# First sums, gate weights and first state of a recurrent stage prepared in the tail of the convolution stage

## The diff under test

In the convolutions' block, TensorE waits after its last sum for five of the seven `pair` chunks and then makes the sums of the recurrent stage's first two chunks tile by tile (`ahead_of`), with the last outer product and the three last transposes in between; the tiles of the sixth and seventh `pair` chunk come last. ScalarE copies the first of the two sums to SBUF at the end of the block. `V`, `U`, the first half of `H` and the biases are loaded in this block, into parts of `work` that the convolutions have finished with. The wait for the last stores moves from the end of the block to those that need it in the next. VectorE makes the inverse roots of a step's two norms (second norm of the chunk before, first norm of this one) in one chain (`both_scales`), and ScalarE copies the last convolution sum one step earlier (`summed`). The attention stage only gets another place for two small tiles.

```diff
@@ -45,7 +45,7 @@
 RAISE = 100000.0
 SPLIT = 70
 RP, RX = 3, 3
-WORK = 2 * NQ * CH + (RX + 2) * NQ * D
+WORK = 6584
 assert TABLE >= DUMP + LANE and TABLE >= (N + 3) * N and PAD_SRC * N < DUMP
 
 f32, f16, bf16, i32 = mybir.dt.float32, mybir.dt.float16, mybir.dt.bfloat16, mybir.dt.int32
@@ -132,10 +132,23 @@
             work = c.enter_context(nc.sbuf_tensor("work", [128, WORK], f32))
             attention(nc, sem, PS, x, aW, xhD, x1D, xh1D, A, trow[0:P], ident, identh, col, scat_sems, scatD, WT,
                       room, work, landed, split)
+            ahead = dict(bi=c.enter_context(nc.sbuf_tensor("bi2", [128, 6], f32)),
+                         bh=c.enter_context(nc.sbuf_tensor("bh2", [128, 6], f32)),
+                         bs=c.enter_context(nc.sbuf_tensor("bs2", [128, 4], f32)),
+                         V=work[:, 0:2 * GATES].rearrange("p (a g) -> p a g", a=2),
+                         U=work[:, 2 * GATES:4 * GATES].rearrange("p (a g) -> p a g", a=2))
+            for i, name in enumerate(("H", "aT", "HN")):
+                at = 4 * GATES + i * 2 * CH
+                ahead[name] = work[:, at:at + 2 * CH].rearrange("p (a n) -> p a n", a=2)
+            at = 4 * GATES + 6 * CH
+            ahead["stg"] = work[0:P, at:at + NQ * 128].bitcast(f16).rearrange("p (k a d) -> p k a d", a=2, d=128)
+            assert at + NQ * 128 <= WORK
+            ahead.update((n, sem("g_" + n)) for n in ("loaded", "V_in", "H_in", "agg_r", "aT_r", "bs_r"))
             feat = room[0:P].rearrange("p h n -> p (h n)").bitcast(f16).rearrange("p (t a d) -> p t a d", a=2, d=S2)
-            convolutions(nc, sem, PS, cW, cB, scat_sems, scatD, WT, x1D, x2D, hTD, xhTD, A, ident, identh, col, feat, work, landed, split)
-        recurrent(nc, sem, PS, bih, bhh, l0b, l1b, b1, b2, out, scat_sems, scatD, WT, VD, whhD, l0D, l1D, w12D, x2D, xhTD, hnD, hTD,
-                  big, A, ident, feat)
+            convolutions(nc, sem, PS, cW, cB, scat_sems, scatD, WT, x1D, x2D, hTD, xhTD, A, ident, identh, col, feat, work, landed, split,
+                         bih, bhh, VD, whhD, ahead)
+            recurrent(nc, sem, PS, l0b, l1b, b1, b2, out, scat_sems, scatD, WT, VD, l0D, l1D, w12D, x2D, xhTD, hnD, hTD,
+                      big, A, ident, feat, ahead)
 
 
 def pieces(big):
@@ -929,9 +942,11 @@
         mx = sb("mx", [P, 4, T])
         part = sb("part", [P, T, SC])
         den = sb("den", [P, T])
-        stats = sb("stats", [P, NQ, 6])
+        at = 2 * CH + TB + HB + D
+        stats = spare[0:P, at:at + 6 * NQ].rearrange("p (k n) -> p k n", n=6)
+        rs = spare[0:P, at + 6 * NQ:at + 10 * NQ].rearrange("p (i k) -> p i k", k=NQ)
+        assert at + 10 * NQ <= T * D
         mv = sb("mv", [P, NQ, 2])
-        rs = sb("rsa", [P, 4, NQ])
         far = sb("far", [P, 1])
         nhalf = sb("nhalf", [P, 1])
         oneh = sb("oneh", [P, 1], f16)
...
@@ -1346,6 +1362,9 @@
         (loaded, aT_r, o_r, y_r, rl_r, var_r, nb_r, n_r,
          x_r, chain, x1_in, x2_out, pair_r, tr_r, hs_r, hs_out0, hs_out1) = (sem("c_" + i) for i in names)
         hs_out = (hs_out0, hs_out1)
+        ahead["stores"] = (x2_out, hs_out0, hs_out1)
+        bi, bh, bs, V, U, H, aT2, first_loads, V_in, H_in, next_agg, next_aT, bs_r = (
+            ahead[n] for n in ("bi", "bh", "bs", "V", "U", "H", "aT", "loaded", "V_in", "H_in", "agg_r", "aT_r", "bs_r"))
         assert CL == 3
 
         S, B0 = CL * SC, (CL - 1) * SC
@@ -1377,14 +1396,19 @@
                     for to in (hTD[:, 0, ch * CH:ch * CH + w], xhTD[:, ch * CH:ch * CH + w]):
                         sp.dma_start(to, hs[:, ch % 2, 0:w]).then_inc(hs_out[ch % 2], 16)
                 for s in range(B0, S):
+                    if s == S - 2:
+                        sp.wait_ge(agg_r, S)
+                        sp.dma_start(V, VD[0].rearrange("p (a g) -> p a g", a=2)).then_inc(V_in, 16)
+                        sp.dma_start(U, whhD.rearrange("p (a g) -> p a g", a=2)).then_inc(first_loads, 16)
+                    if s == S - 1:
+                        sp.wait_ge(n_r, count(s, 0))
+                        sp.wait_ge(hs_out0, 64)
+                        sp.dma_start(H[:, 0, 0:CH], hTD[:, 0, 0:CH]).then_inc(H_in, 16)
                     rows_out(s)
                     if s >= B0 + 2:
                         turned_out(s - 2)
                 turned_out(S - 2)
                 turned_out(S - 1)
-                sp.wait_ge(x2_out, 16 * SC)
-                sp.wait_ge(hs_out0, 32 * (SC - SC // 2))
-                sp.wait_ge(hs_out1, 32 * (SC // 2))
 
             @block.tensor
             def _(pe):
@@ -1428,15 +1452,37 @@
                             last = nc.tensor.matmul(PS[s % 2][:, q * P:(q + 1) * P], g[:, ch * NQ + q, part, :], identh[0:P, 0:P],
                                                     start=False, stop=(q == k_of(s) - 1 and part == 1))
                     last.then_inc(agg_r, 1)
-                    if s == S - 1:
-                        outer(s)
-                for s in range(S - 3, S):
-                    turn(s)
+
+                def ahead_of(ch, lo, hi):
+                    for j in range(lo, hi):
+                        for part in range(2):
+                            last = nc.tensor.matmul(PS[(7, 0)[ch]][:, 0:CH], pair[:, j, part, :], A[:, j, ch * CH:(ch + 1) * CH],
+                                                    start=(j == 0 and part == 0), stop=(j == T - 1 and part == 1))
+                    if hi == T:
+                        last.then_inc(next_agg, 1)
+                pe.wait_ge(pair_r, SC - 2)
+                ahead_of(0, 0, 8)
+                outer(S - 1)
+                ahead_of(0, 8, 14)
+                turn(S - 3)
+                ahead_of(0, 14, (SC - 2) * NQ)
+                ahead_of(1, 0, 12)
+                turn(S - 2)
+                ahead_of(1, 12, (SC - 2) * NQ)
+                pe.wait_ge(pair_r, SC - 1)
+                ahead_of(0, (SC - 2) * NQ, (SC - 1) * NQ)
+                ahead_of(1, (SC - 2) * NQ, (SC - 1) * NQ)
+                turn(S - 1)
+                pe.wait_ge(pair_r, SC)
+                ahead_of(0, (SC - 1) * NQ, T)
+                ahead_of(1, (SC - 1) * NQ, T)
 
             @block.scalar
             def _(act):
                 act.dma_start(W[:], cW.rearrange("l p d -> p l d")).then_inc(loaded, 16)
                 act.dma_start(bias[:], cB.rearrange("(o l) d -> o l d", o=1).to_broadcast([P, CL, D])).then_inc(loaded, 16)
+                act.dma_start(bi[:], bih.rearrange("(c p) -> p c", p=128), allow_slow_non_contiguous=True).then_inc(first_loads, 16)
+                act.dma_start(bh[:], bhh.rearrange("(c p) -> p c", p=128), allow_slow_non_contiguous=True).then_inc(first_loads, 16)
 
                 def high(to, t):
                     nc.scalar.activation(to[:, t, 0, :], xr[:, t, :], ACT.Identity, scale=col[:, 3, t:t + 1]).then_inc(hi_r, 1)
@@ -1470,15 +1516,21 @@
                         act.wait_ge(hs_out[ch % 2], 32 * (ch // 2))
                     nc.scalar.copy(hs[:, ch % 2, 0:k_of(s) * P], PS[4 + ch % 2][:, 0:k_of(s) * P]).then_inc(hs_r, 1)
 
-                for s in range(S):
-                    l, ch = divmod(s, SC)
+                def summed(s):
                     w = k_of(s) * P
                     act.wait_ge(agg_r, s + 1)
                     if s:
                         act.wait_ge(o_r, s)
                     nc.scalar.activation(aT[:, 0:w], PS[s % 2][:, 0:w], ACT.Copy, scale=1.0 / UP).then_inc(aT_r, 1)
+
+                for s in range(S):
+                    l, ch = divmod(s, SC)
+                    if s < S - 1:
+                        summed(s)
                     act.wait_ge(y_r, s + 1)
                     nc.scalar.activation(y[:, 0:k_of(s), :], y[:, 0:k_of(s), :], ACT.Relu).then_inc(rl_r, 1)
+                    if s == S - 2:
+                        summed(S - 1)
                     if ch and l < CL - 1:
                         highs(s - 1)
                     if ch and l == CL - 1:
@@ -1492,6 +1544,8 @@
                 norm2(S - 1)
                 out(S - 2)
                 out(S - 1)
+                act.wait_ge(next_agg, 1)
+                nc.scalar.activation(aT2[:, 0, 0:CH], PS[7][:, 0:CH], ACT.Copy, scale=1.0 / UP).then_inc(next_aT, 1)
 
             @block.vector
             def _(dve):
@@ -1533,6 +1587,13 @@
                     dve.wait_ge(var_r, count(s, second))
                     root(V_, dn, inv, var, sd)
                     V_.scalar_tensor_tensor(nb, mv[:, second, 0:k, 0], -1.0, inv, ALU.mult, ALU.mult).then_inc(nb_r, 1)
+
+                def both_scales(s):
+
+                    var, sd, inv, nb = (st[:, :, i, :] for i in range(4))
+                    dve.wait_ge(var_r, count(s, 0))
+                    root(V_, dn, inv, var, sd)
+                    V_.scalar_tensor_tensor(nb, mv[:, :, :, 0], -1.0, inv, ALU.mult, ALU.mult).then_inc(nb_r, 2)
 
                 def total(s):
                     v = xr[:, tiles_of(s), :]
@@ -1551,6 +1612,8 @@
```

(55 more changed lines are left out.)

## The program it belongs to

```python
# convolutions (three layers; norm and the self loops as in a graph convolution)
h = relu(segment_sum((x @ W[l])[src] * norm, dst) + b[l])
x = layer_norm(h) + x                        # then the residual of the whole stage
h = relu(layer_norm(x))                      # input of the recurrent stage
# recurrent stage, five steps
agg = segment_sum((h @ W[l])[src], dst)
gi, gh = agg @ w_ih.T + b_ih, h @ w_hh.T + b_hh
r = sigmoid(ir + hr); z = sigmoid(iz + hz)
h = (1 - z) * tanh(in_ + r * hn) + z * h
```

## Baseline

| | before |
|---|---|
| median of 3 runs (range) | 2295.78 us (2294.08 to 2297.16) |
| profiled execution, its own time | 2300.83 us |
| profiled execution, span | 2299.0 us |
| TensorE busy | 2152.8 us, 94% of the span |
| VectorE busy | 996.6 us, 43% |
| ScalarE busy | 772.3 us, 34% |
| GpSimd busy | 668.7 us, 29% |
| mean granted TensorE clock | 0.959 |

### Profiler output for the unedited kernel

How to read it: one execution, slowest core, us unless ns; L and a number is a source line. 1 busy time by engine, 2 the same in 40 slices (tenths; PEclk the granted TensorE clock), 3 DMA queues, 4 the chain that set the end, 5 groups by cost and what they waited for, 6 DMA issues and landing times.

```text
span 2299.0 us, 27809 instructions
## 1 busy us (share of the span) xinstructions
PE 2152.8 (94%) x9972; PEld 1204.6 (52%) x9973; DVE 996.6 (43%) x2800; ACT 772.3 (34%) x1417; POOL 668.7 (29%) x495
## 2 busy tenths in 40 slices
PE   5899788998899995999999999999999999999998
PEld 3455486555555543454455544565445544455545
DVE  8699799999744463331212211211121111113303
ACT  2688687988733332221111111111111111112200
POOL 3000001011244442434444344434444344441000
PEclk9999856999999997999999999999999999999999
DMA  6200282445311213242222322232222322124783
GB/s 180 81 9 9 66 261 68 153 151 184 115 9 1 29 28 95 50 92 47 32 45 38 71 49 28 36 76 50 27 39 41 77 34 32 23 48 137 274 306 131
DMA packets 187420, 185.26 MB, mean 81 GB/s; under 512 B 112016, under 2 KB 174308, under 8 KB 183343
## 3 DMA queue, kind: packets, MB, share of 16 engines
q1 hardware_dynamic: 124860, 176.70, 24.7%
q0 software_dynamic: 56752, 1.28, 7.2%
q10 hardware_dynamic: 5681, 5.62, 0.7%
HBM read 100.38 MB, written 83.17 MB: 80 GB/s over the span
## 4 chain that ended last, share of the span: by engine, by line
PE 59%; DVE 1%; DMA 0%; ACT 0%; issue 0%; SPq 0%; DVEq 0%
PE banks L1774 26%; PE banks L1799 24%; PE banks L1894 6%; PE banks L1852 1%; PE banks L1760 1%; DMA room<-hnD 0%; PE banks L1913 0%; PE banks L1861 0%; DVE HN L2062 0%; DVE banks L2057 0%; ACT banks L1972 0%; DVE HN L2059 0%; PE banks L1869 0%; PE banks L1877 0%; DVE big L2120 0%
## 5 line engine op out<-in xcount | busy, mean ns | idle before, releaser
L900 POOL DMA_INDIRECT WT<-lists x321 | 497.0, 1548 | 688.9 <-DMA WT<-lists 681.2
L1774 PE MATMUL banks<-big,room 125*128 125x500 f16 (+1 forms) x3150 | 606.0, 353 | 6.7 <-PEq L1357 4.4
L1774 PEld LDWEIGHTS banks<-big,room 125*128 125x128 f16 x3150 | 306.5, 97 | 296.1 <-issue 11.8
L1799 PE MATMUL banks<-aT,V 128*128 128x500 f32 (+1 forms) x756 | 296.9, 539 | 3.0 <-DVE HN L2062 3.0
L1799 PE MATMUL banks<-H,U 128*128 128x500 f32 (+1 forms) x732 | 292.4, 540 | 0.5 <-issue 0.5
L1799 PEld LDWEIGHTS banks<-aT,V 128*128 128x128 f32 x756 | 143.5, 191 | 145.5 <-issue 98.2
L2050 DVE SCALAR_TENSOR_TENSOR HN<-banks,bh,HN 128x500 f32<-128x500 f32 (+1 forms) x70 | 47.8, 682 | 369.5 <-ACT HN L1970 346.5
L1799 PEld LDWEIGHTS banks<-H,U 128*128 128x128 f32 x732 | 137.0, 190 | 125.8 <-issue 90.2
L1970 ACT ACTIVATE HN<-banks,bs 128x500 f32<-128x500 f32 (+1 forms) x70 | 44.3, 633 | 373.9 <-PE banks L1799 373.9
L1175 PE MATMUL banks<-room,work 125*128 125x500 f32 (+1 forms) x350 | 153.7, 550 | 7.3 <-ACT room L1100 6.4
L900 POOL DMA_INDIRECT WT<-work x70 | 109.4, 1562 | 139.4 <-DMA WT<-work 136.0
(11 more groups left out here) (308 smaller groups left out, 2452.0 us busy)
## 6 DMA issues: line engine op xcount, KB each, us to landing
big<-WT SPq DMA_DIRECT2D x25, 1562.5 KB, 7.2
WT<-zero SPq DMA_DIRECT2D x39, 980.0 KB, 6.5
hTD<-HN SPq DMA_DIRECT2D x40, 250.0 KB, 2.1
hnD<-stg SPq DMA_DIRECT2D x32, 250.0 KB
H<-hTD SPq DMA_DIRECT2D x16, 500.0 KB, 4.8
room<-hnD SPq DMA_DIRECT2D x4, 1792.0 KB
work<-xhD SPq DMA_DIRECT2D x28, 224.0 KB
hTD<-HN SPq DMA_DIRECT2D x30, 187.5 KB, 2.1
```

The lines of the kernel that those rows point to most:

```text
L900: nc.gpsimd.indirect_dma_start(out=WT, out_offset=bass.IndirectOffsetOnAxis(ap=lists[:, 0, t - first:t - first + 1], axis=0), in_=lists[:, ...
L1774: last = nc.tensor.matmul(SUMS[s % 2][half][:, 0:wid(ch)], rows_, A[:, j, cols(ch)], start=(j == 0 and part == 0), stop=(j == T - 1 and pa ...
L1799: last = nc.tensor.matmul(PS[bank][:, 0:w], wt_[:, kt, g:g + 128], v[:, kt, 0:w], start=(n == 0), stop=(n == len(terms) - 1))
```

## Measured

Run time went down by 0.6%.

The changed kernel takes 2281.74 us (median of 4 runs, 2280.3 to 2284.81) against 2296.38 us for the kernel before (4 runs, 2294.08 to 2297.16). The ratio is 0.994, with a 95% interval of 0.9924 to 0.9956: 14.6 us gained, between 10 and 17 us. The range forecast was 2275.5 to 2284.0 us.

The account below looks back on a forecast made before the run. TensorE was taken to set the recurrent stage's end: matmuls from 876.5 us, done near 901.7 us, then copy and block change, gates near 903 instead of 919.57 us. The 16.5 us gained gave 2279.3 us, range 2275.5 to 2284.0.

Parts of the forecast that it names:

- The 100 sum matmuls: Border of the two stages, TensorE: may start at 876.5 us, when five of seven pair chunks are complete, instead of 896.60 us.
- Their stretch: TensorE at the border: 21.5 us for 100 matmuls, 1.7 us slow start, about 2 us outer product and transposes; end near 901.7 us.
- The last of the seven chunks of features (`pair`): VectorE's last pair chunk: some 3 to 4 us later than before, near 896 us, still ahead of TensorE.
- ScalarE's copy of the first sum and the change of blocks: Between TensorE's end near 901.7 us and the first gates: 0.59 us for the copy, about 1 us for the block change.
- the forecast of 903 us: Start of the recurrent stage's first gates: near 903 us instead of 919.57 us.
- The one chain in which VectorE now makes the inverse roots of two norms: Convolution steps: saves VectorE about 2 us a step, but beside ScalarE's norm, so counted as nothing.
- GpSimd's second part of the edge weights: Starts some 6 us later; last store issued at 2082.2 us, weight loads wait until 2122.2 us, so 40 us slack suffices.
- The forecast gain of 16.5 us: Border of the two stages: first gates near 903 us instead of 919.57 us, 16.5 us gained.
- the strongest way to a slower kernel: Moved matmuls stay at the lower clock, taking 43 us; gates near 924 us, 2300 us total; slower given 0.03.

## Review

### Why the prediction was right, and where its steps were off

The main cause is TensorE work put into TensorE's idle time, together with the loads that this work used to hide. Near the end of the convolutions TensorE waited for ScalarE and VectorE in three gaps (7.8, 8.4 and 2.6 us), then 4.4 us for the change of blocks, and only then made 100 sum matmuls of 23.1 us ahead of the first gates. With the matmuls run in the gaps, and the loads issued early, the gates start at 901.32 us instead of 919.57 us. With the matmuls alone put back, the kernel takes 2297.1 us (0.9998 of before, 0.9989 to 1.0008); with the three loads alone put back, 2290.5 us; with both moved, 2281.7 us. The two parts need each other: moved loads without the sums give nothing that can be measured, moved sums without the loads 5.4 us, both 14.6 us. The other parts of the change, such as the moved waits for the stores, are in the kernel with the sums put back too, so they give nothing measurable without the sums.

Point by point:

- The 100 sum matmuls were to start when the fifth of the seven chunks of features is complete, at 876.5 us. They started at 875.94 us, as soon as that chunk was there, so the step was right. The 0.6 us between the two are not the change's own: this execution was already 0.9 us ahead before the border, and lost 0.25 us of that to VectorE's joint chain (below).
- Their stretch was put at 25.2 us: 21.5 us at full clock, 1.7 us for a slow start, 2 us for the outer product and the transposes. It took 24.38 us without a gap: 21.5 us, 2.0 us (the first 16 matmuls took 5.43 us where full clock gives 3.44 us), and only 0.9 us for the rest, which was sized too large. The slow start varies: in the four traces with moved matmuls the first 16 took between 4.88 and 6.39 us.
- The last of the seven chunks of features (`pair`) was to come 3 to 4 us later because the outer product stands behind 16 matmuls, and still ahead of TensorE. It came 3.0 us later, at 895.36 us, and TensorE got to it at 899.31 us. Right.
- ScalarE's copy of the first sum and the change of blocks were put behind each other, at 0.59 and about 1 us, which the forecast of 903 us takes as 1.3 us; TensorE was idle for 1.0 us. The copy needs only the first of the two sums and began at 899.93 us, before TensorE had ended the second, so most of it cost nothing. The gates came 1.7 us sooner than 903 us, the sum of these three differences (0.6, 0.8 and 0.3 us).
- The one chain in which VectorE now makes the inverse roots of two norms was counted as nothing, since it runs beside ScalarE's norm. That step missed the sign of a small term: the shorter chain frees VectorE, which then only waits longer (2.37 us instead of 0.33 us), while ScalarE's norm starts 0.24 us later. The joint chain's instructions hold twice the elements, yet follow each other nearly as fast (0.200 us instead of 0.196 us). Most of the 0.24 us lies ahead of its first instruction, which starts 0.21 us behind the later of the two variances instead of 0.08 us, and ahead of its last (0.27 us instead of 0.20 us). With two chains TensorE's waits in the last layer were 0.24 us shorter per step.
- The prediction did not see the table load. In the kernel before, ScalarE copied the first sum in the new block and loaded the sigmoid table behind that copy, at 909.86 us, 12.4 us ahead of the first sigmoid. The change takes this copy out of the block, and the load came at 904.18 us, when the first gate was ready. It delayed the first sigmoid to 905.47 us and TensorE by some 0.6 to 0.7 us; a tiny sigmoid at the start of the block took that back (11.84 us to 11.22 us). The Trainium skill, page "ScalarE: Activation LUTs", section "What ACT_TABLE_LOAD costs", gives about 1283 ns for such a load; the trace agrees with 1.28 us.
- GpSimd's second part of the edge weights was to start 6 us later, and the weight loads to move by 16.5 us the other way, within 40 us of slack. The slack was enough, but the shift was wrong: GpSimd loaded its list 4.4 us later (901.48 us instead of 897.04 us), and its first store started 0.5 us sooner (905.06 us instead of 905.53 us). In the profiled execution the last store came 12.1 us later and left 9.6 us; in two kernels that differ from the changed one only on VectorE or ScalarE it came 1.6 us sooner than before and left 20 and 22 us. So the slack differs from execution to execution; GpSimd waited between 664.8 and 693.7 us for its own stores in the six traces, longest in the changed kernel's.

The forecast gain of 16.5 us stands against 16.7 us won at the border in the traces and 14.6 us (10 to 17 us) in the timed runs. That 16.5 and 16.7 us lie so close is partly luck: the stretch and the change of blocks were put 1.1 us too long, and the late table load, which the prediction did not have, and the joint chain took 0.9 us back. The difference between the traces and the timed runs isn't assigned: the clock of TensorE moves single executions by more (see below). That the moved matmuls would run at the lower clock throughout, the strongest way to a slower kernel, did not come: they ran at 2.4 GHz after the first 3.9 us.

### What to carry to other kernels

Look for a stage border where the engine that sets the end first waits for others and then does work whose inputs were long complete, and move that work into the wait tile by tile, in the order in which its inputs arrive. Move with it every load that it used to cover, or the wait for the loads takes its place: here TensorE then stood for 8.8 us, and the kernel took 2290.5 us instead of 2281.7 us. A shorter chain on an engine that isn't the limit gained nothing here, and as it joined an urgent result to one that was not, the urgent one came 0.24 us later; an instruction that used to trigger a table load early is also part of what is moved.

### What the runs showed of the hardware

- After gaps of nearly the same length TensorE's clock was not always the same. After 1.90 to 1.91 us of idle time ahead of the last gates, the next 8 matmuls took 2.79 us in three of the six traces (the changed kernel, the one with the sums put back, the one with the loads put back), and 4.01, 4.08 and 4.48 us in the other three. After gaps of 2.03 to 2.37 us one trace of six was slow (15.39 us against 13.71 us for 64 matmuls). Each of these falls cost 1.7 us or so, and they are part of why the two profiled executions differ by more than the change is worth. The mean granted clock of the four timed runs of the changed kernel goes with their times: 0.967 at 2280.3 and 2280.73 us, 0.965 at 2282.76 us, 0.964 at 2284.81 us. The Trainium skill, page "TensorE: Matmul & The Clock Gate", section "What's actually happening", has a clock gate set the array's clock by how busy it has lately been; the traces agree in that each of these falls came right after a gap, but the length of the gap alone did not decide it here.
- A load of ScalarE's function table can stand behind the wait of the instruction that needs it: it began at 904.18 us, with the gate, though ScalarE had been idle for 3.66 us. With the loads of the weights and the state put back it began at 914.21 us, after 13.57 us of idle time.
